# Gated cross-attention with an int8 linear: all five engines' lists in a new order, the carried state as 32x32 tiles copied by ACT, small inputs as one block

**Profiler page.** The page is one execution under the profiler, slowest core; times in us unless marked ns, Lnnn a source line. Parts: engine busy times, 40 slices in busy tenths (PEclk is TensorE's granted clock), DMA queues, the critical chain, the costliest instruction groups (busy, mean ns, idle before and its releaser), DMA issues.

```text
span 412.1 us, 12191 instructions
## 1 busy us (share of the span) xinstructions
PE 328.7 (80%) x4044; PEld 242.5 (59%) x4044; DVE 306.3 (74%) x886; ACT 280.9 (68%) x723; POOL 245.9 (60%) x264
## 2 busy tenths in 40 slices
PE   0364389898789879888989889888988898999921
PEld 0233257676567667666767667666766665777710
DVE  1423627787799679977799779967888679998972
ACT  1755246796688678867788668767856666878761
POOL 7003222874687647955588467855677568976563
PEclk9999999999999999999799989998989999999965
DMA  5676765441444555455425644444434331433202
GB/s 175 186 205 198 227 216 153 131 135 46 138 134 157 159 159 157 128 164 157 123 65 168 177 136 146 157 134 132 133 93 114 110 103 44 108 101 106 79 26 76
DMA packets 53550, 55.19 MB, mean 134 GB/s; under 512 B 9896, under 2 KB 44940, under 8 KB 53260
## 3 DMA queue, kind: packets, MB, share of 16 engines
q1 hardware_dynamic: 53488, 54.42, 44.3%
HBM read 36.63 MB, written 8.39 MB: 109 GB/s over the span
## 4 chain that ended last, share of the span: by engine, by line
PE 31%; DVE 27%; issue 17%; ACT 8%; DMA 5%; POOL 4%; DVEq 1%; POOLq 0%; ACTq 0%
PE qk_ps L1112 7%; DMA x_in<-x 5%; PE ub_ps L1178 4%; PE misc L1214 4%; DVE z_amax L970 3%; DVE lin L993 3%; PE u_ps L1138 3%; DVE z_scale L976 3%; DVE c_sb L829 3%; PE misc L1162 3%; ACT z L575 3%; DVE f_st L784 2%; DVE h_var L952 2%; DVE ss L943 2%; DVE r_st L811 2%
## 5 line engine op out<-in xcount | busy, mean ns | idle before, releaser
L1112 PE MATMUL qk_ps<-q_blk,kT 128*128 128x256 f32 (+1 forms) x512 | 101.6, 389 | 0.7 <-DVE c_sb L829 0.7
L1112 PEld LDWEIGHTS qk_ps<-q_blk,kT 128*128 128x128 f32 (+1 forms) x512 | 66.9, 168 | 16.6 <-DVE c_sb L829 3.2
L480 POOL TENSOR_TENSOR y<-y,w_head 128x512 f32<-128x512 f32 x32 | 40.9, 1279 | 54.6 <-DVE y L961 54.6
L829 DVE TENSOR_TENSOR c_sb<-d_sb,qk_ps 128x512 f32<-128x512 f32 x96 | 65.1, 679 | 3.9 <-ACT d_sb L549 2.9
L549 ACT ACTIVATE d_sb<-arg_ps 128x512 f32<-128x512 f32 x96 | 56.7, 591 | 5.0 <-PE arg_ps L1092 3.0
L1138 PE MATMUL u_ps<-c_sb,v_row 64*32 64x64 f32 (+1 forms) x2048 | 48.7, 225 | 1.6 <-DVE c_sb L829 1.6
L1073 PE MATMUL misc<-consts,q_row 128*128 128x128 f32 x128 | 24.0, 320 | 30.0 <-ACT q_row L565 20.1
L409 POOL TENSOR_TENSOR q_dec<-q_row,decay_col 128x256 f32<-128x256 f32 x32 | 19.7, 617 | 46.2 <-PE misc L1165 42.8
L1138 PEld LDWEIGHTS u_ps<-c_sb,v_row 64*32 64x32 f32 (+1 forms) x2048 | 34.5, 108 | 14.6 <-DVE c_sb L829 1.8
L488 POOL TENSOR_TENSOR res<-res,y 128x512 f32<-128x512 f32 x32 | 40.8, 1275 | 2.5
L401 POOL TENSOR_TENSOR res<-res,lin 128x512 f32<-128x512 f32 x32 | 40.7, 1271 | 2.2 <-DVE lin L993 2.2
(11 more groups left out here) (114 smaller groups left out, 724.8 us busy)
## 6 DMA issues: line engine op xcount, KB each, us to landing
x_in<-x SPq DMA_DIRECT2D x32, 256.0 KB, 3.4
kT<-ctx_T SPq DMA_DIRECT2D x32, 256.0 KB, 3.6
c_in<-ctx SPq DMA_DIRECT2D x32, 256.0 KB, 4.5
q_blk<-qT SPq DMA_DIRECT2D x128, 64.0 KB, 2.9
res<-x SPq DMA_DIRECT2D x32, 256.0 KB, 3.1
out<-res SPq DMA_DIRECT2D x32, 256.0 KB, 2.2
arg_rhs<-c_rhs SPq DMA_DIRECT2D x2, 912.0 KB
arg_rhs<-parts SPq DMA_DIRECT2D x48, 8.0 KB, 2.1
```

What stands on the lines that cost most here:

```text
L480: pool.tensor_tensor(y_rows, y_rows, w_head[:, :].unsqueeze(1).to_broadcast([P, T, E]), ALU.mult).then_inc(y_weighted, 1)
L829: dve.tensor_tensor(c_sb[:, i], d_sb[:, i], qk_ps[(b.n + i) % 2][:, :, :], ALU.mult)\
L1112: return pe.matmul(bank[keys, heads], kT[:, b.n % KSLOTS, n, t, keys], q_blk[:, b.n % BLOCKS, :, c:c + HALF], start=True, stop=True)
```

**Old kernel.**

- time, median of 3 runs: 421.64 us (419.97 to 423.9)
- profiled execution, time / span: 414.46 us / 412.1 us
- busy share of the span: PE 80%, DVE 74%, ACT 68%, POOL 60%, PE weight loads 59%
- chain that ended last, by engine: PE 31%, DVE 27%, issue 17%, ACT 8%, DMA 5%, POOL 4%
- mean granted TensorE clock: 0.959
- DMA: 55.19 MB, mean 134 GB/s

**Reference program.**

```python
# x: (32, 256, 256), ctx: (32, 256, 256); 8 heads of 32
def _mlstm_parallel_stabilized(q, k, v, igate_preact, fgate_preact):
    log_fg = jax.nn.log_sigmoid(fgate_preact[..., 0])
    cs = jnp.cumsum(log_fg, axis=-1)
    fg_mat = cs[..., :, None] - cs[..., None, :]
    log_D = jnp.where(mask, fg_mat + igate_preact[..., 0][..., None, :], -jnp.inf)   # mask: lower triangle
    max_log_D = jnp.max(log_D, axis=-1, keepdims=True)
    D = jnp.exp(log_D - max_log_D)
    C = jnp.einsum('bhsd,bhtd->bhst', q, k / sqrt(DH)) * D
    normalizer = jnp.maximum(jnp.abs(jnp.sum(C, axis=-1, keepdims=True)), jnp.exp(-max_log_D))
    return jnp.einsum('bhst,bhtd->bhsd', C / (normalizer + EPS), v)

def _L0_xattn_ref(q, k, v, ...):      # gates from concat(q, k, v) @ kernel + bias
    return multihead_layernorm(_mlstm_parallel_stabilized(...)) * outnorm_weight

def _L0_ffn_ref(lhs, rhs):            # rows of lhs and columns of rhs scaled to int8
    q_lhs = clip(round(lhs / lhs_scale)); q_rhs = clip(round(rhs / rhs_scale))
    return (q_lhs @ q_rhs) * lhs_scale * rhs_scale

x = x + jnp.tanh(g_xattn[0]) * _L0_xattn_ref(_layernorm(x), ctx_1024, ctx_1024, ...)
x = x + jnp.tanh(g_ffn[0]) * _L0_ffn_ref(_layernorm(x), L0_ffn_rhs)
```

**Patch.** The order of the calls, and some of their offsets, change in the lists of all five engines. The state is made as eight 32x32 products, one for each head, instead of two 128x128 ones of which a mask keeps the heads' blocks; ACT copies state and q_decT together into one of two buffers, and DVE's masked copy is gone. The carried state's matmuls come after two of the groups instead of first. Gate kernels, biases and the two gains arrive as one block; x, ctx, out, rhs and the norm's weights lie in memory by partition; the exponent's large constant is loaded once and copied by DVE; the int8 weights are prepared some steps earlier; the first quad's keys enter the gate product earlier, and its split into three parts is done by DVE. The scale of z is computed on a padded block of 3 x 5 numbers, of which two are used.

```diff
-AHEAD, BEHIND = 10, 4
+AHEAD, BEHIND = 12, 6
...
-        q_decT = sb("q_decT", [P, HG, P])
-        state = sb("state", [P, HG, P])
+        carried = sb("carried", [P, 2, HG * DH + HG * P])
...
-        z_amax = sb("z_amax", [P, T])
-        z_scale = sb("z_scale", [P, 2, T])
+        z_amax = sb("z_amax", [P, 3, 6])
+        z_scale = sb("z_scale", [P, 2, 5, 4])
...
             zero = At(0, B)
-            load(x_rows, x_in, x_loaded, zero)
+            load(x, x_in, x_loaded, zero)
+            sp.dma_start(small_in[:, :], small).then_inc(small_loaded, 16)
             sp.dma_start(consts[:, 0:P], c_f32[:, 0:P]).then_inc(ident_in, 16)
-            load_keys(zero)
-            sp.dma_start(g_in[:, 0:1], g_xattn.partition_broadcast(P)).then_inc(gains_in, 16)
-            sp.dma_start(g_in[:, 1:2], g_ffn.partition_broadcast(P)).then_inc(gains_in, 16)
             for b in range(1, SLOTS):
-                load(x_rows, x_in, x_loaded, zero + b)
-                load_keys(zero + b)
-            sp.dma_start(w_in[:, :, 0:NH], ig_kernel.rearrange("(c p) h -> p c h", p=P)).then_inc(gate_in, 16)
-            sp.dma_start(w_in[:, :, NH:], fg_kernel.rearrange("(c p) h -> p c h", p=P)).then_inc(gate_in, 16)
-            sp.wait_ge(preset, 1)
-            for m in range(QUAD):
-                for n, bias in ((0, ig_bias), (NH, fg_bias)):
-                    sp.dma_start(gate_bias[32 * m + n:32 * m + n + NH, :], bias.rearrange("(h a) -> h a", a=1))\
-                      .then_inc(gate_in, 16)
+                load(x, x_in, x_loaded, zero + b)
+                load_keys(zero + (b - 1))
+            load_keys(zero + (SLOTS - 1))
             sp.dma_start(consts[:, P:], c_f32[:, P:]).then_inc(consts_in, 16)
-            sp.dma_start(rhs_in[:, :, :], rhs.rearrange("(c p) n -> p c n", p=P)).then_inc(weights_in, 16)
-            sp.dma_start(ident_b[:, :], c_bf16.bitcast(BF16)).then_inc(weights_in, 16)
-            sp.dma_start(w_norm[:, :], norm_weight.rearrange("h d -> (h d)").partition_broadcast(P))\
-              .then_inc(weights_in, 16)
+            def int8_weights():
+                sp.dma_start(rhs_in[:, :, :].rearrange("p c n -> p (c n)"), rhs).then_inc(weights_in, 16)
+                sp.dma_start(ident_b[:, :], c_bf16.bitcast(BF16)).then_inc(weights_in, 16)
+                sp.dma_start(w_norm[:, :], norm_weight).then_inc(weights_in, 16)
 
             def exponent_constants():
+                sp.dma_start(arg_rhs[:, 0], c_rhs.bitcast(BF16)).then_inc(arg_in, 16)
                 for parity in range(2):
                     sp.dma_start(arg_lhs[:, parity], c_lhs.bitcast(BF16)).then_inc(arg_in, 16)
-                    sp.dma_start(arg_rhs[:, parity], c_rhs.bitcast(BF16)).then_inc(arg_in, 16)
...
             def step(k):
-                load_x(k + 13)
+                store(k + -4)
                 load_kT(k + 9)
+                exponent_operands(k + 2)
+                q_blocks(k + 2)
+                load_x(k + 14)
                 load_ctx(k + 7)
-                q_blocks(k + 2)
                 load_residual(k)
-                exponent_operands(k + 2)
-                store(k + -3)
-            run_steps(step, before={-5: exponent_constants})
+            run_steps(step, before={-8: int8_weights, -6: exponent_constants})
...
             def split_first(b):
-                if starts_quad(b):
...
             def step(k):
-                decayed_q(k + 2)
+                output(k + -3)
+                split_second(k + 3)
+                split_third(k + 3)
                 decayed_k(k + 2)
-                int8_rows(k + -2)
-                split_first(k + 3)
-                split_rest(k + 3)
-                split_second(k + 3)
                 values(k + 4)
-                split_third(k + 3)
-                output(k + -3)
                 weigh_heads(k)
                 residual(k)
+                split_first(k + 4)
+                decayed_q(k + 3)
+                split_rest(k + 4)
+                int8_rows(k + -1)
 
             run_steps(step)
...
-            act.wait_ge(gains_in, 2 * 16)
-            act.activation(g_tanh[:, :], g_in[:, :], ACT.Tanh).then_inc(tanh_done, 1)
+            act.wait_ge(small_loaded, 16)
+            act.activation(g_tanh[:, :], g_in, ACT.Tanh).then_inc(tanh_done, 1)
             act.preload_act_table_set("natural_log_exp_and_others")
...
-            def keep_q_decT(b):
+            def keep_state(b):
                 if b.exists():
                     act.wait_ge(state_made, b.count())
-                    wait(act, cv_made, b + -1)
-                    act.activation(q_decT[:, :, :].rearrange("p g i -> p (g i)"),
-                                   misc[0][:, HG * P:2 * HG * P], ACT.Copy).then_inc(q_decT_kept, 1)
+                    wait(act, cv_made, b + -2)
+                    act.activation(carried[:, b.n % 2], misc[0][:, 0:HG * DH + HG * P], ACT.Copy)\
+                       .then_inc(state_kept, 1)
...
             def step(k):
+                keep_z_qT(k + -4)
+                keep_decay_cols(k + 1)
                 gate_log(k + 3)
                 exponentials(k + -1, HIGH1)
                 z_rows(k + -3)
...
                 q_rows(k + 9)
                 keep_u(k + -1)
                 keep_cs(k + 3)
-                keep_q_decT(k)
-                keep_pre(k + 4)
+                norm_floor(k + 1)
+                keep_state(k)
                 keep_a(k + 3)
                 round_rows(k + -3)
                 squares(k + -1)
                 exponentials(k, LOW)
-                keep_gates(k + 4)
-                norm_floor(k + 1)
                 neg_m127(k + 2)
                 norm_squared(k + -1)
-                exponentials(k, HIGH0)
+                keep_pre(k + 4)
                 decays(k + 2)
                 both_ln(norms_of_x(k + 10))
+                exponentials(k, HIGH0)
+                head_ln(k + -1)
+                keep_gates(k + 4)
                 both_rstd(norms_of_x(k + 10))
+                head_gain(k + -1)
                 gate_exp(k + 4)
-                keep_decay_cols(k + 2)
-                head_ln(k + -1)
-                head_gain(k + -1)
-                keep_z_qT(k + -3)
 
...
+            def copy_exponent_constants():
+                dve.wait_ge(arg_in, 3 * 16)
+                dve.tensor_copy(arg_rhs[:, 1].rearrange("k n g i -> k (n g i)"),
+                                arg_rhs[:, 0].rearrange("k n g i -> k (n g i)")).then_inc(arg_copied, 1)
+            def after_first_scan():
+                copy_exponent_constants()
+                keep_int8_weights()
...
-            def keep_state(b):
-                if b.exists():
-                    dve.wait_ge(q_decT_kept, b.count())
-                    wait(dve, cv_made, b + -1)
-                    dve.tensor_tensor(state[:, :, :], misc[0][:, 0:HG * P].rearrange("p (g n) -> p g n", g=HG),
-                                      head_block, ALU.mult).then_inc(state_kept, 1)
...
+            def split_first_quad(b):
+                if b.n == 0:
+                    dve.wait_ge(m_scanned, 1)
+                    dve.tensor_copy(parts[:, 0], a_m[:, :]).then_inc(part_done[0], 1)
+                    dve.wait_ge(part_done[0], 1)
+                    dve.tensor_tensor(rest[:, :], a_m[:, :], parts[:, 0], ALU.subtract).then_inc(rest_done, 1)
+                    dve.wait_ge(rest_done, 1)
+                    dve.tensor_copy(parts[:, 1], rest[:, :]).then_inc(part_done[1], 1)
+                    dve.wait_ge(part_done[1], 1)
+                    dve.tensor_tensor(parts[:, 2], rest[:, :], parts[:, 1], ALU.subtract).then_inc(part_done[2], 1)
...
-                    dve.tensor_reduce(z_amax[:, :], z[:, :, :], AX_X, ALU.max, apply_absolute_value=True)\
+                    dve.tensor_reduce(z_amax[:, 0, 0:T], z[:, :, :], AX_X, ALU.max, apply_absolute_value=True)\
                        .then_inc(z_amax_done, 1)
 
             def z_scale_of(b):
                 if b.exists():
                     dve.wait_ge(z_amax_done, b.count())
-                    dve.tensor_scalar(z_scale[:, b.n % 2], z_amax[:, :], SCALE_MIN, 1.0 / INT8_MAX,
+                    dve.tensor_scalar(z_scale[:, b.n % 2, :, 0:3], z_amax[:, :, 0:5], SCALE_MIN, 1.0 / INT8_MAX,
                                       ALU.max, ALU.mult).then_inc(z_scale_done, 1)
 
             def z_inverse(b):
                 if b.exists():
                     dve.wait_ge(z_scale_done, b.count())
                     wait(dve, z_round_done, b + -1)
-                    dve.reciprocal(z_inv[:, :], z_scale[:, b.n % 2]).then_inc(z_inv_done, 1)
...
             def step(k):
-                log_forget(k + 3)
-                product(k + -1, HIGH1)
+                linear(k + -4)
                 z_absmax(k + -3)
                 z_scale_of(k + -3)
                 z_inverse(k + -3)
                 x_stats(k + 10)
-                linear(k + -4)
                 negative_a(k + 3)
+                r_stats(k + -2)
```

(144 more changed lines are left out.)

59 lines of the change are left out of this document (24 added, 35 removed).

**Estimate beforehand.** TensorE was taken to set the pace, the vector engine close behind. From 421.6 us, 12 for the middle and 7 for the start came off, 0 for the end: 402.6, predicted as 403 us, between 389 and 420.

**Outcome.** The kernel now needs 10.7% less time.

| | before | after |
|---|---|---|
| time, median | 420.81 us (417.15 to 423.9) | 374.45 us (374.41 to 376.19) |
| ratio | | 0.8934, 95% interval 0.8866 to 0.9002 |
| span of the profiled execution | 412.1 us | 371.0 us |
| start, to the second quad's gate products | 54.64 us | 41.21 us |
| middle, six quads from there | 263.30 us | 236.94 us |

Medians and ranges are over all executions of a set; the ratios leave out those in a kernel's slower state, more than 1.5% above its fastest (of before, the one of 423.9 us).

A forecast was written before the change was run, and what follows sets the result against it.

The forecast's parts named there:

- The steady middle, term of 12 us: Steady batches of 11.1 us, paced by TensorE: 0.4 us off each of some 30 batches, 12 us.
- a part: At the quad's gate work, the new order should hide some of TensorE's idle 1.2 us per batch.
- The vector engine relieved: Freeing the vector engine brings time: its masked state copy, 0.41 us per batch, goes; ACT's copy grows by a quarter.
- The work on TensorE, 0.2 us per batch: State matmuls with 32 moving columns instead of 128: 0.2 us per batch less; no gain from the carried state's matmuls.
- The scale of z: Vector engine's 576 ns operation on two numbers seems held off by another engine; the new shape may save up to 0.4 us.
- The start, term of 7 us: Before the first batch: one small block, early int8 weights, one large constant and longer-row loads bring it forward about 7 us.
- The end, put at 0: At the kernel's end the number of dependent steps stays the same, so no gain: 0.
- The stated danger, 431 us: HIGH1's exponent and product at the step's edges make TensorE wait every batch: 0.3 us more each, 431 us.

**Why the prediction was wrong.**

The direction was right and the sum was not: 402.6 us was forecast, 19 us less than the 421.6 it started from, and the kernel took 374.45 us, 46.4 less than the 420.8 measured for before. Of the 41.1 us between the two profiles, 26.4 lie in the steady middle, for which 12 were forecast, and 13.4 at the start, for which 7 were. The main cause of the gain is the order of the five lists. With everything else of the change in place and the old lists, the kernel took 403.4 us; the new lists take off 28.9 us of that, 24.3 of them in the middle. The clearest single move found is one call of the vector engine's list: lin, the product that empties the PSUM bank which the gate work needs next, now comes first in the step instead of behind four calls on z and x. That move alone took the kernel with the old lists from 403.4 to 388.5 us, and undoing it alone in the finished kernel cost 12.9 us.

**The steady middle, term of 12 us: the step that failed.** The prediction took TensorE's busy 9.9 us per batch, less 0.2, as a floor, and then only 0.4 us per batch off the 11.1, without a reason for stopping there. Measured, the steady batch fell by 1.33 us (5.33 per quad), to 9.85 us, 0.15 above that floor. Mis-sized was what the new order does with the gap: it took away 0.97 of the 1.28 us of TensorE's idle time per batch, not "a part"; 0.28 us more are slow matmuls at a lowered clock, which the sum did not have, and 0.09 the rest. The source of the idle time stood in the trace: of 20.2 us in four quads, 12.4 were 8 waits for lin, which stood behind other work: in one quad its matmuls ended at 224.35 us and it ran at 227.55.

**The vector engine relieved.** That freeing it brings time was wrong in the old order. With the new work alone (state copy gone, scale of z and state matmuls smaller) the vector engine was busy 16.9 us less, yet the kernel gained 0.9%, about 4 us, and its middle 0.8 us. In the new order, with the old work back, the vector engine was busy for 37 us of a 41 us quad, and TensorE still had no wait for lin; it waited some 3 us for the score product (c_sb) between 100 and 320 us. For the waits for lin it mattered when lin ran, not how much the vector engine had to do.

**The work on TensorE, 0.2 us per batch.** Right in kind and a little low. Making the state took 0.53 us before and 0.26 after, and as expected the matmuls of the carried state did not get shorter (0.61 us and 0.64). Put back alone in the finished kernel, the old work (the vector engine's with it) costs 11.7 us, 7.5 of them in the middle, while in the old order removing it brought the middle 0.8 us. That TensorE's waits hid the saving there fits, but how much of the 11.7 us is TensorE's and how much the vector engine's was not separated.

**The scale of z.** The reading, that another engine holds the two-number operation off, was right; its new shape was misread (it reads five of every six numbers and writes three of every four). The mean fell from 576 to 169 ns. In the kernel before its times run from 168 to 1279 ns with a median of 870. The 17 of its 32 executions that took over 0.2 us all began while one of GpSimd's additions (res<-res,y) ran, and ended 22 to 30 ns after it; with the old work put back in the finished kernel, all 29 such executions did so too. One of them, in the kernel before:

```profile
225.47 1.28 POOL L488 TENSOR_TENSOR res<-res,y 128x512 f32<-128x512 f32 x1
225.90 0.87 DVE L976 TENSOR_SCALAR z_scale<-z_amax 128x2 f32<-128x2 f32 x1
```

After, 30 of the 32 padded operations began in the midst of that addition, and all took 168 to 172 ns:

```profile
157.72 1.28 POOL L478 TENSOR_TENSOR res<-res,y 128x512 f32<-128x512 f32 x1 [0.62 <-DMA res<-x]
157.76 0.17 DVE L977 TENSOR_SCALAR z_scale<-z_amax 128x15 f32<-128x15 f32 x1
```

The waiting agrees with the Trainium skill ("SBUF — State Buffer", section "Who interferes with whom"), by which such a tensor_scalar can take a pair of ports shared with GpSimd, and whichever comes second waits for the whole instruction of the other. What the padding is worth to the kernel's time by itself was not measured.

**The start, term of 7 us.** Right in kind; right in size by the medians, low by the profiles. Adding the new start to the kernel with the new work and the old lists brought 7.6 us by the medians (410.9 to 403.4). In the profiles the second quad's gate products came 10.0 us sooner by it (53.05 to 43.06) and 13.4 us sooner in all; 1.6 us of the rest came with the new work and 1.9 with the new lists. The end, put at 0, gave 1.3 us.

**The stated danger, 431 us.** The prediction feared that HIGH1's exponent and product at the step's edges close a longer loop between the engines. That was misread from the diff. They moved from the end of one step to the start of the next on one engine and the other way on another; in a list that repeats, those are the same place, but for the few calls they passed. TensorE's waits for ACT's exps and the vector engine's products after the change came to 3.6 us between 100 and 290 us, none over 0.3 us.

**Not in the prediction: the clock.** TensorE's granted clock falls from 2.4 to 1.2 GHz for some microseconds after some of its idle gaps, in the kernel before's steady middle three times after a wait for lin and once after another. In the kernel before, TensorE was busy for 1.30 of the 3 us from 192 us on, and then worked at half clock until about 201 us (windows of 3 us):

```profile
192.00:195.00 3.00, 1.30 (x32) 1.10 (x21) 1.99 (x7) 1.38 (x3) 1.52 (x2) 0.86 0.74 223
195.00:198.00 3.00, 3.00 (x16) 2.87 (x16) 0.25 (x2) 1.04 (x4) 0.43 (x1) 0.50 0.37 99
198.00:201.00 3.00, 3.00 (x16) 1.91 (x15) 2.87 (x13) 2.01 (x5) 3.00 (x5) 0.50 0.08 15
```

Three of five steady quads had such falls, none after. Put back lin alone and three of five do again, the first four quads taking 42.0 and 43.1 us with a fall and 40.7 and 40.8 without: so the wait costs twice, once as idle time and once as 1.3 to 2.4 us of slow matmuls in some quads. The Trainium skill ("TensorE: Matmul & The Clock Gate", section "What's actually happening") says that recent activity releases the throttle; the rows agree in kind, 1.30 busy of 3 us ahead of the fall. The mean granted clock of the whole execution hides all this (0.959 before, 0.956 after): the changed kernel also ran its filling at 1.2 GHz from 27.5 to 44.5 us.

**What stays open.** Besides lin, ACT's new list matters about as much (its old one alone costs 16.7 us) and those of POOL and SP less (5.6 us). These prices are not to be added: lin back, ACT back and POOL and SP back make 35.2 us, more than the 28.9 us of all five lists. That one late list is enough to make TensorE wait would explain it and was not tested. TensorE's own new list, with the gate copies moved to match, brought 2.5 us alone and nothing on top of lin's move. With the old lists, lin first left 14 us to the finished kernel, which no single call was found to carry; which calls of ACT's list carry its part was not tried. The differences between the finished kernel and the runs join sets timed apart and are uncertain by some 5 us; the steady quads at full clock (39.4 us finished, 40.7 with lin back, 42.1 with ACT's old list, 44.2 with all old lists) are not.

**What to carry to other kernels.**

In a pipeline of static lists, look first for an operation that frees a bank the busiest engine needs next, and see whether it stands behind work that nobody waits for; moving that one call was worth 13 to 15 us here, against about 4 for work removed from the vector engine and TensorE together in the same old order. When the busiest engine is at 88%, as TensorE was in the steady quads, and the rest is waits for engines that are not full, let the forecast's range go down to its busy time: here 9.85 us per batch were reached, with 9.9 busy before. Read a reordering as a rotation first: a call moved from the end of step k to the start of step k+1 has not moved.

**What the hardware showed.**

The clock's fall did not need a long pause, and the same pause did not always bring it. In the kernel before, a gap of 1.7 us (the wait for lin ahead of the cumulative sums, at 192.5, 238.4 and 282.8 us) was followed by 1.2 GHz within 2 us each time; a gap of the same 1.7 us at 104.1 us, in the first steady quad, was not. With the old lists, gaps of 1.6 us at 91.9, 225.2 and 270.8 us were followed by a fall, and those at 136.8 and 181.0 us were not. A gap that was no wait for lin did it too: 1.35 us at 301.8 us of the kernel before, ahead of the transposes of q. With ACT's old list a gap of 1.35 us in every quad brought no fall in the steady middle.

Four 32x32 matmuls in the corners of the array took together what one 128x128 took (0.64 against 0.61 us per batch for the same 128 columns), so cutting off the masked part saved nothing there; it saved time only where the moving columns fell from 128 to 32 (0.53 to 0.26 us).

An operation of the vector engine on two numbers took 0.17 us at its shortest and up to 1.28 us when one of GpSimd's additions of 1.28 us was running, always until 22 to 30 ns after that addition's end; on a padded block of 15 numbers it took 168 to 172 ns in all 32 executions, 30 of them in the midst of such an addition.
